# Weight maxima across the partitions on TensorE, later loads, and fewer, longer stack and z transfers

## The chip, the cores and the metric

One core of a Trainium2 chip runs the kernel. The metric is the device time of one execution in microseconds; the kernel before takes 705.09 us, the median of three runs (704.9 to 705.11).

## The reference

For a batch of 32 sequences of 256 tokens with 128 features, the reference computes a layer norm, linear attention with a second-order Taylor feature map, a projection and a residual, then a second norm, a choice of two of eight experts by the first token, both experts' two-layer GELU networks, and a second residual.

```python
q, k, v = x @ Wq, x @ Wk, x @ Wv                    # 16 heads, 16 features of q and k, 64 of v
A = tril(taylor_exp(q) @ taylor_exp(k).T)           # [1, x, x x^T], = ((s + 1)^2 + 1) / 2 of the score s
y = (A @ v) / (row sums of A + eps)
x = x + y.reshape(b, l, 1024) @ Wo
idx = top_k(x2[:, 0, :] @ Wr + br, 2)               # x2: the second norm of x
x = x + sum over the two experts (gelu(x2 @ W1 + b1) @ W2 + b2) / 2
```

## The kernel before

All weights stay on chip, and the 32 sequences, called batches below, run through a software pipeline written out by hand. `iterations` walks b from -2 to 34. In step b the kernel does the first norm of batch b + 2 (NORM), the projections of batch b + 1 (HEAD), the attention of batch b, the row sums of b - 1 (SUM), what follows attention for b - 2 (OUT), and the experts of b - 3 (EXP). The steps -2 to 4 and the last ones are written out, the others are a loop over two steps. The order on each engine is the order of its `run` function; semaphores join the engines.

**Weights.** Projections run in fp16 in two parts, so each of Wq, Wk and Wv is scaled by a power of two near its largest magnitude and split into a high part and a low part. `scale_weights` on VectorE waits for all three weights, takes the largest magnitude of each in each partition (line 570), lets GpSimd reduce these over the partitions (`partition_all_reduce`, line 454), and works out the powers of two (lines 574 to 585). `split_weights` makes the two parts for q and for k in step -2, before xT_lo is made, and for v in step -1 after the low parts of q and k.

**Projections to scores.** For q and for k, TensorE projects (line 837), ScalarE writes the high part (`high_part`, line 493), VectorE the low part (`low_part`, line 631), SyncE stores both to DRAM (`store_parts`, line 325) and reads them back in the row order that the scores need (`stack`, line 342): four transfers of 128 KB for q_stack and four for k_stack per batch. TensorE's `scores` of a batch waits for both. v is projected in four pieces (line 847), each copied out by ScalarE (line 498); the transpose of x for the next batch (line 824) and its copy xT_hi (line 558) come last in a step. Then `square(p)` on ScalarE (line 478) turns the scores of a pair of heads into attention, VectorE adds one, GpSimd masks.

**Row sums.** TensorE sums the rows (line 814), ScalarE copies them (line 517), SyncE reorders them (`sums`, line 351), VectorE inverts them to z, and z goes through DRAM (`z_dram`) into z_wide, where every head's 64 partitions get the same numbers (line 368). VectorE multiplies y by it (line 656), and TensorE projects (line 857).

**Other loads.** Wo, the experts' weights and the biases are fetched in seven transfers right behind the first inputs (lines 314 to 321). ScalarE halves b2 at step 0 (line 506), and TensorE waits for these loads at step 2. PSUM is held by ps_s (scores), ps_y and three banks ps_m in turn.

Of the kernel before, what the change touches and what calls it, by code (L numbers as in the profile page):

```python
# [39 lines left out]
P = 128  # L40
# [13 lines left out]
BANKS = 3  # L54
SAME_BANK = {"router": "down"}
# [102 lines left out]
def block_kernel(nc, x, wq, wk, wv, wo, wr, br, w1, b1, w2, b2, out):  # L158
# [20 lines left out]
    z_dram = nc.dram_tensor("inverse_sums", (PAIRS, 2, L), F32).ap()  # L179

    with ExitStack() as ctx:  # L181
# [22 lines left out]
        w_absmax = sb("w_absmax", [P, 3])  # L204
        w_max = sb("w_max", [P, 3])
        w_floor = sb("w_floor", [P, 3])
        w_pow2 = sb("w_pow2", [P, 3])
        w_inv = sb("w_inv", [P, 3])
        w_gain = sb("w_gain", [P, 3])
# [14 lines left out]
        qk_parts = sb("qk_parts_sb", [P, 2, QT, 2, L], F16)  # L224
# [34 lines left out]
        w_loaded = sem("w_loaded")  # L259
        rest_loaded = sem("rest_loaded")  # L260
        absmax_done = sem("absmax_done")
        wmax_done = sem("wmax_done")
        scale_step = sem("scale_step")
        w_hi_done = {c: sem(f"w_{c}_hi_done") for c in "qkv"}
# [37 lines left out]
        n_stack = 16 * 4  # L302
# [4 lines left out]
        def _(sp):  # L307

            sp.dma_start(x_in[0][:, :, :], x_v[0]).then_inc(x_loaded[0], 16)
            for name, w in (("q", wq), ("k", wk), ("v", wv)):  # L310
                lo, hi = w_cols[name]
                sp.dma_start(wqkv[:, lo:hi], w).then_inc(w_loaded, 16)
            sp.dma_start(x_in[1][:, :, :], x_v[1]).then_inc(x_loaded[1], 16)
            sp.dma_start(wo_sb[:, :, :], wo.rearrange("(c p) d -> p c d", p=P)).then_inc(rest_loaded, 16)
            sp.dma_start(w1_sb[:, :, :], w1.rearrange("e d f -> d e f")).then_inc(rest_loaded, 16)
            sp.dma_start(w2_sb[:, :, :], w2.rearrange("e f d -> f e d")).then_inc(rest_loaded, 16)
            sp.dma_start(b2_half[:, :, :], b2.unsqueeze(0).broadcast_to([P, E, D])).then_inc(rest_loaded, 16)
            sp.dma_start(wr_sb[:, :], wr).then_inc(rest_loaded, 16)
            sp.dma_start(br_sb[:, :], br.unsqueeze(0)).then_inc(rest_loaded, 16)
            with nc.allow_non_contiguous_dma(reason="a kilobyte of biases, once"):  # L320
                sp.dma_start(b1_sb[:, :], b1.rearrange("e f -> f e")).then_inc(rest_loaded, 16)
            def store_parts(b, n, c):
                reach_apart(sp, split_done[c], b + 2, w_loaded)
                reach_apart(sp, stacked[c], times(n_stack, b, 1), w_loaded)
# [19 lines left out]
            def run(it):  # L344
# [29 lines left out]
                if isinstance(b, int) and b == 1:  # L374
                    sp.dma_start(x_res[:, :, :], x_v[0]).then_inc(x_res_loaded, 16)
# [556 lines left out]
```

## Time and profile before

| | us |
|---|---|
| timed runs, median | 705.09 |
| profiled execution | 704.51 |
| its span, first to last instruction | 702.7 |
| TensorE busy | 652.1 (93%) |
| VectorE busy | 523.4 (74%) |
| ScalarE busy | 461.0 (66%) |
| GpSimd busy | 358.9 (51%) |

The rows below are of the one profiled execution; times count from the start of its span. PE is TensorE's matmul, PEld its weight load, DVE VectorE, ACT ScalarE, POOL GpSimd, SP SyncE. In brackets stands how long the engine had been idle before an instruction, and what ended that; "issue" means nothing that the profile shows.

### The profile page before, as it was taken

What the parts mean: (1) busy time and instruction counts of PE and PEld (TensorE: products, weight loads), DVE (VectorE), ACT (ScalarE), POOL (GpSimd) and SP (SyncE); (2) the same over time, 40 slices, a digit from 0 to 9 for tenths busy, and PEclk for the clock granted to TensorE, in tenths of its full rate; (3) what the DMA queues carried; (4) which work ended last, traced back from release to release, by engine and by line L of the source; (5) the groups of instructions that cost most, each with busy time, mean ns of one, the idle gap of its engine ahead of it and who ended that gap; (6) DMA issues with size and microseconds to landing.
All of it is one profiled execution on the core that took longest, in us unless ns stands there. A gap on an engine that the chain in (4) does not pass through costs nothing. (4 is left out here: it accounts for less than half of the span.)

```text
span 702.7 us, 18206 instructions
## 1 busy us (share of the span) xinstructions
PE 652.1 (93%) x5952; PEld 433.8 (62%) x5952; DVE 523.4 (74%) x1268; ACT 461.0 (66%) x739; POOL 358.9 (51%) x651
## 2 busy tenths in 40 slices
PE   0588999999999999999999999999999999999854
PEld 0244667666666676666666766666667666666553
DVE  3467878788787787787877878878778778777721
ACT  0568677666776776667767766677677666786410
POOL 1144655565545555555455555554655555655621
PEclk9999999999999999999999999999999999999986
DMA  6336666566666665566566656666666556665330
GB/s 180 102 109 168 167 159 163 137 151 148 160 147 158 159 158 146 140 150 159 145 158 159 158 143 147 142 163 144 158 158 157 147 143 147 161 138 138 77 76 15
DMA packets 119852, 100.78 MB, mean 143 GB/s; under 512 B 17938, under 2 KB 111378, under 8 KB 119826
## 3 DMA queue, kind: packets, MB, share of 16 engines
q1 hardware_dynamic: 119826, 100.44, 58.5%
q8 instruction: 15, 0.25, 0.1%
q14 instruction: 11, 0.09, 0.1%
HBM read 78.39 MB, written 21.50 MB: 142 GB/s over the span
## 5 line engine op out<-in xcount | busy, mean ns | idle before, releaser
L415 POOL TENSOR_SCALAR_AFFINE_SELECT a_sb<-a_sb 128x512 f32<-128x512 f32 x256 | 187.1, 731 | 187.4 <-DVE a_sb L619 187.4
L478 ACT ACTIVATE a_sb<-ps_s,t_scale 128x768 f32<-128x768 f32 x256 | 223.9, 908 | 82.3 <-PE ps_s L784 81.2
L619 DVE TENSOR_SCALAR a_sb<-a_sb 128x768 f32<-128x768 f32 x256 | 163.2, 638 | 55.7 <-ACT a_sb L478 55.1
L801 PE MATMUL ps_y<-a_sb,v_sb 128*64 128x256 f32 (+1 forms) x2048 | 195.3, 333 | 0.0
L801 PEld LDWEIGHTS ps_y<-a_sb,v_sb 128*64 128x64 f32 x2048 | 127.2, 137 | 57.4 <-issue 20.6
L857 PE MATMUL ps_m<-wo_sb,y_sb 128*128 128x128 f32 x1024 | 123.7, 279 | 0.4 <-DVE y_sb L656 0.4
L857 PEld LDWEIGHTS ps_m<-wo_sb,y_sb 128*128 128x128 f32 x1024 | 117.7, 193 | 6.2 <-issue 5.3
L486 ACT ACTIVATE y_sb<-ps_y 128x512 f32<-128x512 f32 x128 | 77.8, 608 | 35.6 <-PE ps_y L801 35.6
L656 DVE TENSOR_TENSOR y_sb<-z_wide,y_sb 128x512 f32<-128x512 f32 x128 | 95.9, 789 | 3.5 <-DMA z_wide<-inverse_sums 3.5
L625 DVE TENSOR_TENSOR a_sb<-a_sb 128x512 f32<-128x512 f32 x128 | 86.9, 679 | 0.5 <-POOL a_sb L415 0.5
L498 ACT ACTIVATE v_sb<-ps_m,v_scale 128x512 f32<-128x512 f32 x128 | 83.3, 711 | 5.3 <-PE ps_m L847 5.2
L631 DVE TENSOR_TENSOR qk_parts_sb<-ps_m,qk_parts_sb 128x512 f16<-128x512 f32 x64 | 43.9, 686 | 42.5 <-ACT qk_parts_sb L493 42.5
L781 PE MATMUL ps_s<-q_stack,k_stack 64*128 64x256 f16 x512 | 57.8, 274 | 9.2 <-ACT a_sb L478 4.3
L404 POOL TENSOR_SCALAR var<-mv 128x2 f32<-128x2 f32 x64 | 27.0, 422 | 71.1 <-DVE mv L640 67.5
L814 PE MATMUL ps_m<-a_sb,pick_group 128*32 128x512 f32 x512 | 61.8, 600 | 0.9 <-DVE a_sb L625 0.9
L406 POOL TENSOR_TENSOR rstd<-var,minus_half 128x2 f32<-128x2 f32 x64 | 53.0, 828 | 8.5
L781 PEld LDWEIGHTS ps_s<-q_stack,k_stack 64*128 64x128 f16 x512 | 25.3, 93 | 44.7 <-issue 34.4
L847 PE MATMUL ps_m<-w_hi,xT_hi 128*128 128x512 f16 x128 | 49.5, 387 | 3.5 <-DVE w_lo L603 3.5
L493 ACT ACTIVATE qk_parts_sb<-ps_m 128x512 f16<-128x512 f32 x64 | 38.1, 597 | 21.9 <-PE ps_m L837 19.8
L426 POOL COPY w_sel<-w_sb 128x128 f32 x64 | 20.4, 318 | 60.7 <-issue 60.7
L784 PE MATMUL ps_s<-q_stack,k_stack 64*128 64x128 f16 x512 | 49.6, 216 | 0.0
L847 PE MATMUL ps_m<-w_hi,xT_lo 128*128 128x512 f16 x128 | 49.3, 385 | 0.0
(67 smaller groups left out, 790.2 us busy)
## 6 DMA issues: line engine op xcount, KB each, us to landing
z_wide<-inverse_sums SPq DMA_DIRECT2D x64, 512.0 KB, 6.8
qk_parts<-qk_parts_sb SPq DMA_DIRECT2D x64, 256.0 KB, 2.3
q_stack<-qk_parts SPq DMA_DIRECT2D x128, 128.0 KB, 2.7
k_stack<-qk_parts SPq DMA_DIRECT2D x128, 128.0 KB, 2.7
x_in<-in_L_attn_hidden_states SPq DMA_DIRECT2D x32, 128.0 KB, 7.0
x_res<-in_L_attn_hidden_states SPq DMA_DIRECT2D x32, 128.0 KB, 6.7
out<-y_out SPq DMA_DIRECT2D x32, 128.0 KB, 3.4
w_sb<-in_L_ffn_W SPq DMA_DIRECT2D x2, 512.0 KB
```

What stands on the lines that cost most here:

```text
L415: pool.affine_select(out=blocks, in_=blocks, compare_op=ALU.is_ge, fill=0.0, base=0, pattern=[[0, 2], [0, 2], [1, P]], channel_multiplier= ...
L478: nc.scalar.activation(a_sb[par][:, p, :, P:P + HC], ps_s[p % 2][:, :, 0:HC], ACT.Square, bias=1.0, scale=t_scale[:, 0:1]).then_inc(square ...
L486: nc.scalar.activation(y_sb[side][:, 2 * g:2 * g + 2, :], ps_y[:, :, :], ACT.Copy).then_inc(y_copied[g], 1)
L498: nc.scalar.activation(v_sb[nxt][:, i // VC, (i % VC) * 512:(i % VC + 1) * 512], ps(f"v{i}")[:, :], ACT.Copy, scale=v_scale[:, 0:1]).then_ ...
L619: dve.tensor_scalar(part, part, 1.0, None, ALU.add).then_inc(one_added[p], 1)
L625: last = dve.tensor_tensor(part[:, :, 0:P], part[:, :, P:2 * P], part[:, :, 2 * P:3 * P], ALU.add)
L656: dve.tensor_tensor(part, z_wide[:, 2 * g:2 * g + 2, :], part, ALU.mult).then_inc(y_normed[g], 1)
L781: pe.matmul(ps[:, i, P:HC], k_stack[par][rows[i], p, P:2 * P], q_stack[par][rows[i], p, :], start=True, stop=True)
L801: last = pe.matmul(ps_y[i * DV:(i + 1) * DV, p % 2, 0:cols[1] - cols[0]], v_sb[side][:, t, h * DV:(h + 1) * DV], a_sb[side][:, p, i, cols[ ...
L814: last = pe.matmul(ps[TILE * g:TILE * (g + 1), :].rearrange("p (i c n) -> p i c n", i=2, n=P), pick_group[:, k, :], keys[:, :, 0::3, :], s ...
L847: last = pe.matmul(ps[:, :], xt[:, t * P:(t + 1) * P], w[:, cols], start=(n == 0), stop=(n == 2))
L857: last = pe.matmul(ps[:, t * D:(t + 1) * D], y_sb[par][:, p, c * P:(c + 1) * P], wo_sb[:, p, :], start=(p == 0), stop=(p == PAIRS - 1))
```

## The change

The maxima of q and k are reduced as soon as these two weights have landed, before xn is made, and that of v in the next step, between the low parts of q and k. Their way over the partitions is now TensorE's: a transpose of the column of maxima into two partitions, a reduction on VectorE, three small steps there, and a matmul with ones that spreads the powers of two to all partitions. Splitting k moves behind xT_lo. The seven other loads are issued in step 0 behind x_in, and halving b2 moves from step 0 to step 2. The parts of q and k lie in another order in DRAM and in the stacks, so that each stack takes two transfers of 64 rows of 4 KB, to every second partition, in place of four of 32 rows. z lies in DRAM with the two heads of a pair apart, so that each partition of z_wide reads one run of 8 KB in place of eight of 1 KB; the sums take two transfers in place of one to bring them into that order.

```diff
-    z_dram = nc.dram_tensor("inverse_sums", (PAIRS, 2, L), F32).ap()
+    z_dram = nc.dram_tensor("inverse_sums", (2, PAIRS, L), F32).ap()
...
-        n_stack = 16 * 4
+        n_stack = 16 * 2
...
             sp.dma_start(x_in[1][:, :, :], x_v[1]).then_inc(x_loaded[1], 16)
-            sp.dma_start(wo_sb[:, :, :], wo.rearrange("(c p) d -> p c d", p=P)).then_inc(rest_loaded, 16)
...
+            def load_rest():
+                sp.dma_start(wo_sb[:, :, :], wo.rearrange("(c p) d -> p c d", p=P)).then_inc(rest_loaded, 16)
+                sp.dma_start(wr_sb[:, :], wr).then_inc(rest_loaded, 16)
+                sp.dma_start(br_sb[:, :], br.unsqueeze(0)).then_inc(rest_loaded, 16)
...
+                    sp.dma_start(b1_sb[:, :], b1.rearrange("e f -> f e")).then_inc(rest_loaded, 16)
+                sp.dma_start(w1_sb[:, :, :], w1.rearrange("e d f -> d e f")).then_inc(rest_loaded, 16)
+                sp.dma_start(w2_sb[:, :, :], w2.rearrange("e f d -> f e d")).then_inc(rest_loaded, 16)
+                sp.dma_start(b2_half[:, :, :], b2.unsqueeze(0).broadcast_to([P, E, D])).then_inc(rest_loaded, 16)
...
-                sp.dma_start(parts_dram[n].rearrange("odd part d g n -> (d g) odd part n"),
+                sp.dma_start(parts_dram[n].rearrange("part odd d g n -> (d g) part odd n"),
                              qk_parts[:, n]).then_inc(parts_out[c], 16)
...
-                for odd in range(2):
-                    for a in range(2):
-                        rows = slice(odd * STACK + a * 2 * DK, odd * STACK + (a + 1) * 2 * DK)
...
+                for m in range(2):
+                    if c == "q":
+                        src = parts_dram[n].rearrange("part odd d g n -> (odd d) part (g n)")
+                        dst = q_stack[nxt][m::2]
+                    else:
+                        src = parts_dram[n, m].rearrange("odd d g n -> (odd d) (g n)").unsqueeze(1)
+                        src = src.broadcast_to([2 * DK, 2, PAIRS * L])
+                        dst = k_stack[nxt][m::2]
+                    sp.dma_start(dst.rearrange("p g n -> p (g n)"), src).then_inc(stacked[c], 16)
...
-                    sp.dma_start(sums[:, :], rowsum[0::COPIES, :].rearrange("g (c n) -> g c n", n=T * H)
-                                 ).then_inc(sums_loaded, 16)
+                    for i in range(2):
+                        sp.dma_start(sums[i * DV:(i + 1) * DV, :],
+                                     rowsum[0::COPIES, i * L:(i + 1) * L].rearrange("g (c n) -> g c n", n=T * H)
+                                     ).then_inc(sums_loaded, 16)
...
-                                     z_dram[:, i, :].unsqueeze(0).broadcast_to([DV, PAIRS, L])).then_inc(z_widened, 16)
+                                     z_dram[i].unsqueeze(0).broadcast_to([DV, PAIRS, L])).then_inc(z_widened, 16)
...
+                if isinstance(b, int) and b == 0:
+                    load_rest()
...
-                    pool.partition_all_reduce(w_max[:, :], w_absmax[:, :], P, bass.bass_isa.ReduceOp.max
-                                              ).then_inc(wmax_done, 1)
...
-                if b == 0:
+                if isinstance(b, int) and b == 2:
                     act.wait_ge(rest_loaded, 16 * 7)
...
+            def maxima(g):
+                for i, c in enumerate(WEIGHT_PAIRS[g]):
+                    dve.wait_ge(w_loaded[c], 16)
+                    lo, hi = w_cols[c]
+                    last = dve.tensor_reduce(w_absmax[:, g, i:i + 1], wqkv[:, lo:hi], AX_X, ALU.max, apply_absolute_value=True)
...
+            def scale_weights(g):
+                dve.wait_ge(top_across, g + 1)
+                dve.tensor_reduce(w_top[:, g:g + 1], ps_s[0][0:2, g, 0:P], AX_X, ALU.max).then_inc(top_step, 1)
...
+                dve.tensor_scalar(w_diag[:, g, :], ident[0:2, 0:2], w_top2[:, g:g + 1], None, ALU.mult
+                                  ).then_inc(top_step, 1)
+            def finish_scales(g):
+                dve.wait_ge(pow2_wide, g + 1)
+                dve.tensor_copy(w_pow2[:, g, :], ps_s[1][:, g, 0:2]).then_inc(scale_step, 1)
...
+                if b == -1:
+                    maxima(1)
                 if HEAD in it.parts:
                     low_part("k", 1)
...
                 if b == -1:
+                    scale_weights(1)
+                    finish_scales(1)
                     split_weights("v")
...
                 if b == -2:
-                    scale_weights()
+                    scale_weights(0)
+                    finish_scales(0)
                     split_weights("q")
-                    split_weights("k")
...
                     dve.tensor_tensor(xT_lo[:, :], ps("xT")[:, 0:L], xT_hi[:, :], ALU.subtract).then_inc(xT_split, 1)
+                if b == -2:
+                    split_weights("k")
...
+                def tops_across(g):
+                    pe.wait_ge(absmax_done, g + 1)
+                    pe.transpose(ps_s[0][0:2, g, 0:P], w_absmax[:, g, :], ident[:, :]).then_inc(top_across, 1)
+                def widen_powers(g):
+                    pe.wait_ge(top_step, 4 * g + 4)
+                    pe.matmul(ps_s[1][:, g, 0:2], ones_2[:, :], w_diag[:, g, :], start=True, stop=True
+                              ).then_inc(pow2_wide, 1)
+                if b == -2:
+                    tops_across(0)
...
+                    if b == -1 and g == 0:
+                        tops_across(1)
+                        widen_powers(1)
+                if b == -2:
+                    widen_powers(0)
```

## Rows read from the trace of the kernel before

**Rows 1.** Stretches: length, busy us (instructions) per engine, granted clock, DMA, GB/s.
```profile
24.10:30.60 6.50, 4.66 (x14) 1.81 (x15) 1.56 (x7) 3.97 (x6) 1.00 (x2) 0.74 0.61 182
...
43.80:61.50 17.70, 15.82 (x138) 8.41 (x138) 10.31 (x22) 12.56 (x19) 6.71 (x10) 0.90 0.35 100
...
162.00:262.00 100.00, 99.91 (x928) 66.83 (x926) 80.06 (x194) 71.14 (x114) 54.23 (x101) 1.00 0.62 152
```

**Rows 2.** Timeline, 0 to 18 us: start, length, engine, line, operation, [idle before <-releaser].
```profile
6.39 1.87 DVE L570 TENSOR_REDUCE w_absmax<-wqkv 128x1 f32<-128x256 f32 x3 [0.65 <-DMA wqkv<-in_L_attn_Wv]
...
13.83 0.17 DVE L574 TENSOR_SCALAR w_floor<-w_max 128x3 f32<-128x3 f32 x1 [5.56 <-POOL w_max L454]
...
14.23 0.18 DVE L579 RECIPROCAL w_inv<-w_pow 128x3 f32<-128x3 f32 x1
...
14.84 0.55 DVE L599 TENSOR_SCALAR w_hi<-wqkv,w_gain 128x128 f16<-128x128 f32 x2
...
16.11 0.55 DVE L599 TENSOR_SCALAR w_hi<-wqkv,w_gain 128x128 f16<-128x128 f32 x2
...
17.93 0.37 PE L837 MATMUL ps_m<-xT_hi,w_hi 128*128 128x256 f16 x1 [11.38 <-DVE xT_lo L742]
```

**Rows 3.** Timeline, 21 to 31 us, the path to the first scores.
```profile
21.93 0.74 DVE L599 TENSOR_SCALAR w_hi<-wqkv,w_gain 128x1024 f16<-128x1024 f32 x1
...
24.14 0.38 PE L847 MATMUL ps_m<-w_hi,xT_hi 128*128 128x512 f16 x1 [3.48 <-DVE w_lo L603]
...
29.20 0.38 ACT L558 ACTIVATE xT_hi<-ps_m 128x256 f16<-128x256 f32 x1
...
30.61 0.28 PE L781 MATMUL ps_s<-q_stack,k_stack 64*128 64x256 f16 x2 [1.81 <-DMA k_stack<-qk_parts]
...
30.98 1.69 ACT L478 ACTIVATE a_sb<-ps_s,t_scale 128x768 f32<-128x768 f32 x2 [0.47 <-PE ps_s L784]
```

**Rows 4.** Timeline of TensorE where batches 1 and 2 begin.
```profile
43.82 0.28 PE L781 MATMUL ps_s<-q_stack,k_stack 64*128 64x256 f16 x2 [1.83 <-issue]
...
61.54 0.28 PE L781 MATMUL ps_s<-q_stack,k_stack 64*128 64x256 f16 x2 [0.68 <-DMA k_stack<-qk_parts]
```

**Rows 5.** Timeline of SyncE's queue, 0 to 100 us: transfers issued.
```profile
1.79 0.43 SPq L312 DMA_DIRECT2D wqkv<-in_L_attn_Wk  x1
...
3.23 0.47 SPq L314 DMA_DIRECT2D wo_sb<-in_L_attn_Wo  x1
...
9.64 0.40 SPq L321 DMA_DIRECT2D b_sb<-in_L_ffn_b  x1
...
39.11 2.54 SPq L342 DMA_DIRECT2D k_stack<-qk_parts  x4
41.70 0.58 SPq L373 DMA_DIRECT2D x_in<-in_L_attn_hidden_states  x1
49.22 0.36 SPq L325 DMA_DIRECT2D qk_parts<-qk_parts_sb  x1
...
96.26 1.29 SPq L368 DMA_DIRECT2D z_wide<-inverse_sums  x2
```

**Rows 6.** Transfers issued from 0 to 32 us: KB each, us to landing.
```profile
wqkv<-in_L_attn_Wk SPq DMA_DIRECT2D x1, 128.0 KB, 3.0
```

**Rows 7.** The page's part 6, whole run: transfers, KB each, median us to landing.
```profile
z_wide<-inverse_sums SPq DMA_DIRECT2D x64, 512.0 KB, 6.8
qk_parts<-qk_parts_sb SPq DMA_DIRECT2D x64, 256.0 KB, 2.3
...
k_stack<-qk_parts SPq DMA_DIRECT2D x128, 128.0 KB, 2.7
```

**Rows 8.** TensorE's small fp32 work: timeline of x's transpose; line 871, min/median/max ns.
```profile
5.89 0.66 PE L824 MATMUL ps_m<-ident,xn 128*128 128x128 f32 x2 [5.89 <-DVE xn L647]
...
L871 PE MATMUL ps_m<-wr_sb,x2T x64: 169/170/172, 80.9 to 691.5; 128*1 128x8 f32 x64
```

**Rows 9.** Timeline of VectorE in a full batch, where z_wide is used.
```profile
106.10 1.72 DVE L656 TENSOR_TENSOR y_sb<-z_wide,y_sb 128x512 f32<-128x512 f32 x2
```

More of the change, by code:

```diff
@@ L54 @@
 BANKS = 3
+WEIGHT_PAIRS = ("qk", "v")
 SAME_BANK = {"router": "down"}
@@ L203, in block_kernel @@
         minus_half = sb("minus_half", [P, T])
[L204 to L209, printed above, removed]
+        ones_2 = sb("ones_2", [2, P])
+        w_absmax = sb("w_absmax", [P, 2, 2])
+        w_top = sb("w_top", [2, 2])
+        w_floor = sb("w_floor", [2, 2])
+        w_top2 = sb("w_top2", [2, 2])
+        w_diag = sb("w_diag", [2, 2, 2])
+        w_pow2 = sb("w_pow2", [P, 2, 2])
+        w_inv = sb("w_inv", [P, 2, 2])
+        w_gain = sb("w_gain", [P, 2, 2])
         v_scale = sb("v_scale", [P, 1])
@@ L326, in store_parts @@
                              qk_parts[:, n]).then_inc(parts_out[c], 16)
             def stack(b, n, c, nxt):
[L329 to L342 removed]
+                reach_apart(sp, parts_out[c], times(16, b, 2), w_loaded["q"])
@@ L588, in split_weights @@
             def split_weights(c):
-                i = "qkv".index(c)
+                g = 0 if c in "qk" else 1
+                i = WEIGHT_PAIRS[g].index(c)
+                gain = w_gain[:, g, i:i + 1]
                 lo, hi = w_cols[c]
                 halves = [(w_hi[:, lo:hi], w_lo[:, lo:hi], wqkv[:, lo:hi])]
-                if c != "v":
+                if c in "qk":
                     heads, lows = (w[:, lo:hi].rearrange("p (odd d g) -> p odd d g", odd=2, d=DK) for w in (w_hi, w_lo))
@@ L597, in split_weights @@
                     halves = [(heads[:, odd], lows[:, odd], by_pair[:, odd]) for odd in range(2)]
+                dve.wait_ge(gains_done, g + 1)
                 for head, low, w in halves:
-                    last = dve.tensor_scalar(head, w, w_gain[:, i:i + 1], None, ALU.mult)
+                    last = dve.tensor_scalar(head, w, gain, None, ALU.mult)
                 last.then_inc(w_hi_done[c], 1)
@@ L602, in split_weights @@
                 for head, low, w in halves:
-                    last = dve.scalar_tensor_tensor(low, w, w_gain[:, i:i + 1], head, ALU.mult, ALU.subtract)
+                    last = dve.scalar_tensor_tensor(low, w, gain, head, ALU.mult, ALU.subtract)
                 last.then_inc(w_split[c], 1)
@@ L680, in run @@
                     moments(x_in[par], bn1, bn1_done, mv1, mv1_done, b + 3)
+                if b == -2:
+                    maxima(0)
                 if it.attends:
```

112 lines of the change are left out of this document (52 added, 60 removed).

## The prediction

> **What bounds the kernel now.** I read the stretches first, then TensorE's rows at the start, then SyncE's. The stretch from 162 to 262 us shows TensorE busy for 99.91 of 100 us at the full granted clock [rows 1]. A batch there is bound by TensorE, and the change puts no matmul into the loop and takes none out. Nothing is to be won there, unless a transfer becomes so late that TensorE waits. The time that can move lies before the loop is full, and three places show it. The first is the chain to the first projection. The three weight maxima end at 8.26 us (6.39 + 1.87), VectorE then stands for 5.56 us behind GpSimd's reduction over the partitions, and the first matmul of q starts only at 17.93 us [rows 2]. The second is the chain to the first scores: at 30.61 us TensorE has waited 1.81 us for k_stack [rows 3], whose four issues take about 2.54 us of SyncE (the next batch's, at 39.11 us [rows 5]). The third is the beginning of batches 1 and 2: TensorE stands for 1.83 us before 43.82 us and for 0.68 us before 61.54 us [rows 4]. The second wait names k_stack. The first names "issue", but the four k_stack transfers are issued from 39.11 to 41.65 us [rows 5], the last of them at 41.0, and with the 2.7 us to landing [rows 7] it arrives at 43.7 us. That wait is k_stack's too.
>
> **The profiled execution** took 704.51 us, 1.81 us more than its span of 702.7 us, and the median of the three timed runs is 705.09 us, 0.58 us above it. I take the gain in the span off the median.
>
> **Weights q and k.** Removed: the wait for Wv ahead of the maxima, and GpSimd's reduction. Wk lands at 4.8 us (issued at 1.79 [rows 5], 3.0 us to landing [rows 6]). The three reductions over 1536 columns took 1.87 us [rows 2], 1.22 ns per column, so 256 columns take 0.31 us and the maxima of q and k are there at 5.1 us. Added on TensorE, ahead of the transpose of x: a transpose of two columns. Its price lies between the 0.17 us of the smallest fp32 matmul and the 0.33 us of one 128-column transpose (0.66 for two) [rows 8]. Either way it ends before VectorE is done with xn, which now releases TensorE at 5.89 us [rows 8], so it costs nothing; with its cover gone it would cost 0.33 us. From 5.9 us VectorE reduces 128 PSUM columns (0.16 us by the rate above, no row has this from PSUM; I take 0.3, bounds 0.15 and 0.6), and does three small steps at 0.20 us each (13.83 to 14.23 is two of them [rows 2]), which ends at 6.8 us. The widening matmul is 0.17 us [rows 8], with a crossing to TensorE and one back. No row shows such a crossing alone; the 0.55 us left between 16.11 and 17.93 us, after 1.27 us for split_weights("k"), hold one of them and all of xT_lo [rows 2], so it lies between 0 and 0.55, and I take 0.1, which gives 7.2 us. A copy out of PSUM at 0.2 us, and then what 14.23 to 14.84 us holds, the reciprocal and four small steps, 0.61 us [rows 2]: 8.0 us. Splitting q takes 1.27 us (14.84 to 16.11). Splitting k, equally long, moves behind xT_lo and goes on beside TensorE's work on q, at no cost; if it were uncovered it would cost 1.27 us. So q starts at 8.0 + 1.27 + 0.55 = 9.8 us in place of 17.93, 8.1 us sooner.
>
> The row says 5.56 us for GpSimd's crossing, and the route above, with all its steps, takes 2.9 us from 5.1 to 8.0 us. The Trainium skill speaks against the change here: the page GPSIMD Engine Reference, section 4.1 "Engine selection", wants a reduction along the partitions on GpSimd. By that rule the new route would be no shorter than the old one, which is the third rival below.
>
> **Weights v.** This half gets longer. Its maximum now stands in VectorE's queue between the low parts of q and k, at 1.25 us for 1024 columns, and the low part of k, its store, and k_stack are queued behind it. VectorE waits there for ScalarE for a part of that, so the delay lies between 0 and 1.25 us; I take 0.7. Before, v's split began 4.0 us after q's first matmul (17.93 to 21.93 [rows 2, 3]). Now at 9.8 + 4.0 + 0.7 = 14.5 us a second crossing begins: 0.3 + 0.6 + 0.1 + 0.17 + 0.1 + 0.2 + 0.4 = 1.9 us. From the split's start to the first matmul of v took 2.21 us (21.93 to 24.14 [rows 3]), so v starts at 18.6 us in place of 24.14, only 5.5 us sooner.
>
> **The first scores.** From v's first matmul to the end of xT_hi on ScalarE took 5.44 us (24.14 to 29.58 [rows 3]), which gives 24.1 us. Before, square(0) followed at 30.98 us, because scores waited for k_stack. Now k's parts are stored at 14.5 us and land 2.3 us later [rows 7]. Two k_stack issues at 0.64 us (a quarter of 2.54 [rows 5]) put the second at 17.4 us, and 2.7 us to landing [rows 7] make 20.1 us. A transfer now carries 256 KB; if each issue and each landing doubled it would be 23.4 us, which is still about when TensorE comes free. So v, not k_stack, is late next. square(0) starts at 24.1 in place of 30.98 us: **6.9 us** gained. The b2 halving, which lay in the 1.4 us between 29.58 and 30.98 [rows 3], moves to the start of batch 2, where square(0) and square(1) queue behind it. There TensorE has the weighted values of the batch before, q, and the row sums to do before it needs them, so I cost it at nothing, and at 1.4 us if that cover fails.
>
> **Batches 1 and 2.** Four issues fewer bring k_stack 2.5 us forward (two of q, two of k, 0.64 each), more than the 1.83 and the 0.68 us that TensorE waits [rows 4]: **1.8 and 0.7 us**. From 43.8 to 61.5 us the granted clock averages 0.90 [rows 1], that is 3.5 us at 1.2 GHz in place of 2.4, which costs half of it, 1.75 us. TensorE had just stood for 1.83 us. I take the fall to go with that pause: **1.75 us**, the least certain term, with bounds 0 and 1.75.
>
> **The moved loads.** Seven issues, from 3.23 to 10.04 us [rows 5], leave the start, where nothing waited for them, and follow x_in in batch 0. SyncE is idle there from 42.28 to 49.22 us [rows 5], 6.9 us, against 6.8 us of issues. Fewer stack issues start them 2.5 us sooner, and the gains of batch 1 want the next store 3.5 us sooner, so that store is about 1 us late. Before k_stack of that batch SyncE waits for the row sums anyway, and that hides it: 0, with 1 to 3 us if the transfers themselves are in the way.
>
> **z and the sums.** One more issue for the sums stands ahead of the store of k. z_wide's second issue started at 96.9 us, and with 6.8 us to landing [rows 5, 7] it is there at 103.7; VectorE takes it up at 106.10 [rows 9]. Nothing is gained, and nothing lost while it stays within that.
>
> **Sum:** 6.9 + 1.8 + 0.7 + 1.75 = 11.1 us, and 705.09 - 11.1 = **694.0 us**.
>
> **Rivals.** First: the clock falls anyway. It also averaged 0.74 from 24.1 to 30.6 us [rows 1], 3.4 us at 1.2 GHz, after TensorE had stood for 3.48 us [rows 3]. Now TensorE stands for about 6 us ahead of v, but for two small operations. TensorE was busy for 4.66 us there; if the other 1.3 us had run at 1.2 GHz too, they would have taken 2.6. So a slow v adds up to 1.3 us and a fall that stays in batch 1 adds 1.75: 695.3 to 697.1 us. For it: a longer pause than before. Against it: batch 0 then follows v without the 1.81 us pause. The Trainium skill, page TensorE: Matmul & The Clock Gate, Part 1 "The HAM clock gate", says that the slow clock is the resting state and that work releases it. By that rule v starts slow; the trace agrees so far as 24.1 to 30.6 us goes, at 0.74.
>
> Second: the loads stand in the way of batch 1. Some 2 MB go through the same queue as the store of q, the sums and k_stack. If they hold these up for 3 us, that comes back as a wait before batch 2, and the time is 697 us.
>
> Third: the new crossing is as slow as the old one. With 5.56 us for each, q starts at 5.1 + 5.56 + 1.0 + 1.27 + 0.55 = 13.5 us, v's split at 18.2 + 5.56 + 0.8 = 24.6 and v at 26.8 us, 2.6 us later than now. Square(0) is at 32.2 us, 1.3 us late, and with 2.5 us back from k_stack the kernel takes 704 us. Against it stands every duration above, none over 0.35 us.
>
> Fourth, slower than before: z_wide in runs of 8 KB. Each transfer has 64 runs in place of 512. Were that slower, z_wide would be late in every batch. Its second issue moves 1.3 us forward, to 95.6 us, so it may take 10.5 us where it takes 6.8 [rows 5, 7, 9]; beyond that VectorE's product and then the output projection wait. The gain of 11.1 us is used up where each of 31 batches loses 0.36 us, at 10.9 us to landing. At twice today's 6.8 us, 13.6, the loss would be 3.1 x 31 = 96 us and the time 790 us. Fewer, longer runs of the same bytes speak against it.
>
> **How the numbers follow.** The forecast has 0.57, the clock 0.30, the loads 0.07, the slow crossing 0.02, z_wide 0.03, and 0.01 goes to mishaps that leave the time as it is. The low end is the forecast with v's projection at full clock (half of 3.4 us, 1.7 less) and the delay behind v's maximum at 0.2 in place of 0.7 us, 691.8. The high end takes in the clock and most of the loads, 697.5. A difference under 0.2% (1.4 us) can't be told from none for this kernel. Faster has 0.94, same 0.03, slower 0.03.
>
> **What would show it.** Right: q's first matmul near 9.8 us, v's near 18.6, square(0) near 24.1 with TensorE going straight from the transpose of x into scores; no wait for k_stack before batches 1 and 2; a granted clock near 1 in batch 1; the loop as before. Wrong: TensorE waiting for k_stack at the first scores, clock rows at 0.5 in batch 1, or waits for z_wide in the loop.

## The result, and the profile after

The changed kernel takes 697.37 us, the median of four runs (695.53 to 699.17), beside 705.0 us for the kernel before on the same chip: a ratio of 0.9894 (0.9866 to 0.9922), faster by 7.5 us. Measured again on another chip the ratio was 0.9902 (0.9886 to 0.9919). The forecast was a gain of 11.1 us. On the base of 705.09 us the ratio gives 697.6 us, 3.6 above the forecast and just over the upper end of its range.

The profiled execution took 699.17 us with a span (first to last instruction) of 697.0 us, and was the longest of the four; 2.17 us lie outside the span, 1.81 before. The stretches that answer to [rows 1], TensorE alone (length, busy us and instructions, granted clock, DMA share, GB/s), the second now reaching from batch 1's first scores to batch 2's:

```profile
24.10:30.60 6.50, 4.18 (x45) 1.00 0.28 84
35.66:53.13 17.47, 14.25 (x138) 1.00 0.75 219
162.00:262.00 100.00, 99.91 (x930) 1.00 0.59 152
```

The loop is what it was. Batch 1 runs at the full granted clock (0.90 before), yet the stretch is hardly shorter than the 17.7 us of [rows 1, 4]: its last 2.01 us are a wait, shown below. Next the path to the first scores, which answers to [rows 2, 3, 8] (timeline, 2 to 25 us, VectorE, TensorE and ScalarE):

```profile
3.76 0.71 DVE L581 TENSOR_REDUCE w_absmax<-wqkv 128x1 f32<-128x256 f32 x2
...
7.60 0.16 DVE L614 TENSOR_SCALAR w_gain<-w_inv 128x2 f32<-128x2 f32 x1
...
4.62 0.37 PE L936 MATMUL ps_s<-ident,w_absmax 128*2 128x128 f32 x1 [4.62 <-DVE w_absmax L581]
...
9.63 0.37 PE L875 MATMUL ps_m<-xT_hi,w_hi 128*128 128x256 f16 x1 [2.59 <-DVE xT_lo L778]
13.62 0.27 PE L936 MATMUL ps_s<-ident,w_absmax 128*2 128x128 f32 x1 [1.27 <-DVE w_absmax L583]
...
18.30 0.59 PE L885 MATMUL ps_m<-w_hi,xT_hi 128*128 128x512 f16 x1 [2.91 <-DVE w_lo L633]
...
23.41 0.28 PE L819 MATMUL ps_s<-q_stack,k_stack 64*128 64x256 f16 x2
...
24.21 1.70 ACT L487 ACTIVATE a_sb<-ps_s,t_scale 128x768 f32<-128x768 f32 x2
```

q starts at 9.63 us (forecast 9.8), v at 18.30 (18.6), square(0) at 24.21 (24.1; 30.98 before), and the first scores wait for nothing. Where batches 1 and 2 begin, the answer to [rows 4], with the first y of batch 2:

```profile
35.66 0.29 PE L819 MATMUL ps_s<-q_stack,k_stack 64*128 64x256 f16 x2 [0.29 <-issue]
...
53.13 0.28 PE L819 MATMUL ps_s<-q_stack,k_stack 64*128 64x256 f16 x2 [2.01 <-DMA k_stack<-qk_parts]
53.57 2.83 PE L839 MATMUL ps_y<-a_sb,v_sb 128*64 128x256 f32 x16
```

The wait before batch 1 fell from 1.83 to 0.29 us, the one before batch 2 grew from 0.68 to 2.01 us. Behind it the same 16 matmuls that take 1.52 us elsewhere took 2.83: the granted clock was 0.50 (1.2 GHz) from 54 to 56 us. SyncE's queue says why k_stack was late (it answers to [rows 5]):

```profile
33.13 0.47 SPq L324 DMA_DIRECT2D wo_sb<-in_L_attn_Wo  x1
...
38.54 0.58 SPq L331 DMA_DIRECT2D b_half<-in_L_ffn_b  x1
39.86 0.37 SPq L336 DMA_DIRECT2D qk_parts<-qk_parts_sb  x1
40.92 1.38 SPq L361 DMA_DIRECT2D sums<-rowsum  x2
42.41 0.39 SPq L336 DMA_DIRECT2D qk_parts<-qk_parts_sb  x1
47.16 1.22 SPq L351 DMA_DIRECT2D q_stack<-qk_parts  x2
48.43 0.57 SPq L372 DMA_DIRECT2D inverse_sums<-z  x1
49.04 1.16 SPq L351 DMA_DIRECT2D k_stack<-qk_parts  x2
```

q's store went out at 39.86 us, and q_stack, which reads it back, only at 47.16. The transfers issued from 39 to 43 us show the two stores landing after 6.3 us in the median, k's after 5.4 and q's after 7.2 (2.3 in [rows 7]; x, KB each, median us to landing). 39.86 + 7.2 is 47.06, just when q_stack goes out:

```profile
b_half<-in_L_ffn_b SPq DMA_DIRECT2D x1, 512.0 KB
qk_parts<-qk_parts_sb SPq DMA_DIRECT2D x2, 256.0 KB, 6.3
```

**Where the gain went.** I follow three marks in the span: scores of batch 4 begin (101.44 us before, 93.77 after), TensorE's last wait of 1.22 us for a square in the last batch (the loop's end, 656.57 us before and 649.96 after), and the end of the span. To the first mark the changed kernel is 7.67 us ahead, from there to the second it takes 556.19 in place of 555.13 us, and to the end 47.04 in place of 46.13. 7.67 - 1.06 - 0.91 = 5.70 us, which is 702.7 - 697.0. A second profile of the changed kernel had 9.30 - 0.58 - 1.02 = 7.70 us. In three profiles of the kernel before the first mark lies at 100.79 to 101.84 us, so single marks carry about 1 us. All of the forecast's terms lie ahead of the first mark. So two things are to be explained: why it is not 11.1 there, and what the later stretches lose.

### The profile page after: what moved, and what is told of

Same layout as the page of the kernel before. It is cut to its first block and busy times, and to the rows that moved or that the text cites. A ratio compares the mean times of both kernels' runs of the same rounds, so it can differ in the third digit from the quotient of the medians.

```text
span 697.0 us, 18121 instructions
## 1 busy us (share of the span) xinstructions
PE 654.8 (94%) x5958; PEld 436.0 (63%) x5958; DVE 523.4 (75%) x1279; ACT 460.4 (66%) x739; POOL 355.6 (51%) x651
## 5 line engine op out<-in xcount | busy, mean ns | idle before, releaser
L885 PE MATMUL ps_m<-w_lo,xT_hi 128*128 128x512 f16 x128 | 49.4, 386 | 0.0
```

What stands on the lines that cost most here:

```text
L885: last = pe.matmul(ps[:, :], xt[:, t * P:(t + 1) * P], w[:, cols], start=(n == 0), stop=(n == 2))
```

## The experiments

Each ratio is of four to six runs to the kernel before on the same chip, and the intervals are about 0.2% wide to either side (1.4 us), so that a difference of 1 us between two kernels rests on the traces. The marks are of one profile each. The main theory (A) was that the seven moved transfers delay the stores of batch 1's step; the rivals were the stacks and z themselves (B) and chance (C). "Normalise held" is explained further down: VectorE's product of z_wide and y waits there for GpSimd. A dash is no wait. All the marks, in us:

| kernel | ratio (95%) | wait before batch 1 / 2 | batch 4 begins | from there to the last square wait | to the end |
|---|---|---|---|---|---|
| before | 1 | 1.83 / 0.68 | 101.44 | 555.13 | 46.13 |
| changed | 0.9894 (0.9866 to 0.9922) | 0.29 / 2.01 | 93.77 | 556.19 | 47.04 |
| changed, again | 0.9902 (0.9886 to 0.9919) | - / 1.13 | 92.14 | 555.71 | 47.15 |
| loads at the start | 0.9874 (0.9854 to 0.9893) | 0.38 / - | 91.28 | 556.12 | 47.10 |
| loads at the start, again | 0.9876 (0.9852 to 0.9899) | - / - | 90.88 | 556.20 | 47.12 |
| loads in step -1 | 0.9894 (0.9875 to 0.9913) | 1.80 / 1.72 | 93.25 | 556.14 | 47.01 |
| k_stack ahead of z | 0.9891 (0.9871 to 0.9911) | 0.25 / 1.53 | 94.10 | 556.25 | 46.75 |
| loads at the start, k_stack ahead of z | 0.9877 (0.9861 to 0.9893) | - / - | 90.47 | 556.12 | 47.91 |
| eight stack transfers | 0.9944 (0.9930 to 0.9959) | 2.33 / 3.69 | 98.03 | 555.78 | 46.79 |
| eight stack transfers, loads at the start | 0.9900 (0.9880 to 0.9920) | 0.66 / 0.83 | 93.95 | 556.29 | 47.16 |
| the maxima alone | 0.9914 (0.9900 to 0.9928) | 2.46 / 0.52 | 95.40 | 555.17 | 47.13 |
| crossing on GpSimd | 0.9939 (0.9918 to 0.9960) | - / 1.47 | 96.99 | 556.28 | 47.13 |
| z undone | 0.9903 (0.9884 to 0.9922) | - / 2.06 | 93.13 | 555.21 | 46.86 |
| z undone, again | 0.9883 (0.9865 to 0.9901) | - / 1.97 | 92.74 | 556.28 | 47.18 |
| loads at the start, k_stack ahead of z, z undone | 0.9877 (0.9856 to 0.9897) | 0.17 / - | 90.63 | 556.07 | 46.20 |
| normalise held | 0.9844 (0.9825 to 0.9862) | - / 1.17 | 91.79 | 555.10 | 45.31 |
| loads at the start, k_stack ahead of z, normalise held | 0.9838 (0.9818 to 0.9858) | - / - | 91.04 | 555.17 | 44.19 |
| before, normalise held | 0.9943 (0.9922 to 0.9963) | 1.98 / 0.84 | 102.54 | 555.10 | 44.16 |

### The seven transfers

Issued behind the second x_in again, as before the change:

```diff
+            load_rest()
...
-                if isinstance(b, int) and b == 0:
-                    load_rest()
```

> The changed kernel with one part undone: the seven transfers of the experts' weights and Wo are issued at the start again, right behind the second x_in, as before the change. Theory A (the seven transfers, issued from 33.1 to 39.1 us in the changed kernel, stand in the queues ahead of batch 1's stores; q_stack waits for its store until 47.16 us, k_stack for batch 2 lands 2.0 us late, and the pause lowers TensorE's clock for some 3 us afterwards, 1.4 us more): the wait of 2.01 us before scores of batch 2 is gone, scores of batch 2 at about 51 us instead of 53.13, the clock does not fall at 54 us, and the time is about 694, 3.4 us below the changed kernel, unless the transfers delay the weights of the start, which would show in q's first matmul (9.63 us). Rival B (the bigger stack transfers, the two issues for z or the store of the sums make k_stack late by themselves): the wait stays at about 2 us and the time at about 697.4. Rival C (only the phases of the clock from run to run): wait and time vary without relation to the transfers.

The timeline of SyncE and of TensorE in that kernel:

```profile
40.02 0.37 SPq L338 DMA_DIRECT2D qk_parts<-qk_parts_sb  x1
...
42.67 0.38 SPq L338 DMA_DIRECT2D qk_parts<-qk_parts_sb  x1
43.15 1.22 SPq L353 DMA_DIRECT2D q_stack<-qk_parts  x2
46.70 0.34 SPq L374 DMA_DIRECT2D inverse_sums<-z  x1
47.09 1.36 SPq L353 DMA_DIRECT2D k_stack<-qk_parts  x2
...
9.59 0.37 PE L875 MATMUL ps_m<-xT_hi,w_hi 128*128 128x256 f16 x1 [2.59 <-DVE xT_lo L778]
...
51.31 0.28 PE L819 MATMUL ps_s<-q_stack,k_stack 64*128 64x256 f16 x2
```

The store goes out at the same time (40.02 us), q_stack follows the next store at once, the wait before batch 2 is gone, and the start pays nothing (q at 9.59 us). Batch 4 begins 2.5 us sooner than in the changed kernel's first profile. The stores landed after 2.2 us. So it is the data of the seven transfers, not their 6 us of issues, that costs: from 37 to 42 us the DMA engines are 0.95 busy with them and 0.17 without. In all eight profiles with these transfers in step 0, q's store lands after 5.2 to 7.2 us, and q_stack goes out within 0.1 us of that. The time moved less than theory A said, 0.9874 in place of 0.984: 1.3 to 2.0 us against the two measurements of the changed kernel, whose intervals overlap with this one. A repeat:

> The first experiment once more (the changed kernel with the seven transfers at the start), beside the others on one chip. Theory A: ratio 0.9874 again, within 0.001, no wait for k_stack before batch 2. Rival: 0.989 to 0.990, the changed kernel's own, if the first reading came from the chip.

It gave 0.9876 and no wait. The changed kernel, measured on another chip, had its wait again, though shorter (1.13 us):

> The changed kernel, unaltered, so that the kernels of this group are compared with it on one chip. All theories: a ratio to the kernel before of 0.9894, within its interval of 0.9866 to 0.9922. If the wait of 2.01 us for k_stack before batch 2 comes from the seven transfers (theory A), it is there again at about the same size; if it was a matter of that one run (rival C), it is not.

One step earlier (`b == -1` in the condition):

> The changed kernel with the seven transfers issued one step earlier, in the step of the projections of batch 0 behind its x_in, where SyncE stood without an issue from 18.2 to 27.2 us. Theory A (the seven transfers of batch 0's step delay k_stack of batch 2): the wait of 2.01 us before scores of batch 2 is gone, no fall of the clock behind it, time about 694; if the transfers now stand ahead of batch 1's x_in or k_stack instead, a wait of 1 to 2 us before batch 1 and 695 to 696. Rival B (the stack transfers or z's issues themselves): wait of 2 us before batch 2 as it is, 697.4.

That moves the trouble. Batch 1 now waits 1.80 us, as theory A allowed, since its q_stack goes out at 30.67 us in place of 29.32, behind a store among the seven. Batch 2 still waits 1.72 us, as B had it, although q_stack was not held there: its k_stack took 3.4 to 4.7 us to land, beside z_wide. So a late batch 1 is enough for a late k_stack, and this kernel doesn't part A from B by itself.

```diff
                     stack(b, 0, "q", nxt)
+                    stack(b, 1, "k", nxt)
...
-                if HEAD in it.parts:
-                    stack(b, 1, "k", nxt)
```

> The changed kernel (the seven transfers in batch 0's step) with k_stack issued ahead of z's store on SyncE. In the changed kernel q_stack was issued at 47.16 us, behind a store of q that took 7 us to land among the seven transfers, z at 48.43 and k_stack at 49.04. Theory A (the store's late landing is the cause): k_stack moves ahead of z by one issue, 0.6 us, so the wait before batch 2 stays at 0.5 to 1.4 us; the ratio is 0.988 to 0.990. Theory D (the place behind z is the cause): the wait before batch 2 is gone and the ratio is that of the transfers at the start, 0.9875.

The wait before batch 2 stays at 1.53 us, so the place behind z is not the cause and theory A stands. z_wide in turn came later: TensorE's output projection (Wo) of batch 0 waited 0.65 and 0.49 us for y. With the transfers at the start the same edit changed nothing that can be measured:

> The seven transfers at the start again (as in the first experiment, which gave 0.9874) and k_stack issued ahead of z's store on SyncE, not behind it. With the transfers at the start k_stack was issued at 47.09 us, behind the issue of z at 46.70, which waits for VectorE's reciprocal; scores of batch 2 then began at 51.31 without a wait. Theory D (z's place on SyncE holds k_stack back in the first batches, and the seven transfers only made it worse): k_stack is issued at about 45 us, 2 us earlier, and the margin before batch 2 grows, yet there is no wait left to remove: time 0.987 to 0.9875. Rival: z_wide falls behind instead and the normalisation waits for it in every step: slower by up to 1 us a step, 0.99 and above.

The four ratios with the transfers at the start (0.9874 to 0.9877) all lie below the six with them in step 0 or -1 (0.9883 to 0.9903), kernels with z undone among both, those with the hold, eight stack transfers or the crossing on GpSimd left aside: by their means 1.3 us. Batch 4 here begins at 90.47 us, 10.97 us ahead of the kernel before, which is almost the forecast's whole sum; 0.9877 is 8.7 us, so some 2 us of it are lost later.

### The stack transfers

The loop over `odd` and `a` of the kernel before, with four transfers of 32 rows for each stack, put back into `stack`, and `n_stack = 16 * 4`.

> The changed kernel with four transfers of 128 KB for each stack again, eight a batch, instead of two of 256 KB. The prediction's step: with eight, k_stack for batch 1 is issued at about 32.1 to 34.7 us instead of 31.30 to 32.46 and lands 2 us later, so that the wait before scores of batch 1 (1.8 us in the kernel before, 0.29 in the changed one) is back, and with it a fall of TensorE's clock in batch 1 (1.75 us in the kernel before); the time is 2 to 3.5 us above the changed kernel, 0.992 to 0.9945 of the kernel before. Rival: the four transfers land faster each (2.7 us against 3.3 in the traces) and cost only SyncE's own time; the wait before batch 1 stays under 0.5 us and the time as it is, 0.9894.

2.33 us before batch 1 and 3.69 before batch 2, and 3.0 to 3.5 us in the time: the step holds. The clock did not follow it everywhere, it stayed at 1.00 in batch 1 and fell (0.52 from 58 to 60 us) in batch 2. With the loads at the start:

> The seven transfers at the start and four transfers of 128 KB for each stack, eight a batch; against the first experiment (0.9874) this undoes only the size of the stack transfers. The prediction's step (1.8 us before batch 1, 0.7 before batch 2, and a fall of the clock in batch 1 for 1.75 us): 2.5 to 4.3 us above the first experiment, ratio 0.991 to 0.9935. Rival, from the kernel with the maxima alone (0.9914): 2.8 us, of which z is none, ratio 0.9914. Second rival: the stacks' share is below 1 us, ratio 0.9885.

0.9900, which is 1.7 to 1.8 us above the kernel that differs only in this, and batch 4 begins 2.7 to 3.1 us later. The waits before batches 1 and 2 are 0.66 and 0.83 us, and the first scores wait for k_stack, too, for 1.25 us. By the trace the step is as large as its forecast without the clock (2.5 us), by time about two thirds of that, and these two intervals overlap as well. The kernel with the maxima alone (loads, stacks and z as before):

> The changed maxima alone (TensorE crossing, Wq and Wk first, Wv second), with the other three parts undone: the seven transfers at the start, four transfers for each stack, z in 1 KB runs with one transfer of the sums. The prediction's steps: the start gives its 6.9 us; the waits for k_stack before batches 1 and 2 (1.8 and 0.7 us) and the clock's fall in batch 1 stay as in the kernel before: 698.1 on a base of 705, ratio 0.9902. Rival: the eight transfers of the stacks, now issued closer to the start, come later against scores than before (waits of 2 to 4 us before batch 1), ratio 0.992 to 0.995.

0.9914, which is 6.1 us; the trace is 6.04 us ahead at batch 4. The wait before batch 1 grew to 2.46 us, since scores now come sooner and eight transfers do not.

### The crossing

`partition_all_reduce` in place of the transposes and matmuls, for both groups; the order q and k first is kept.

> The changed kernel with the maxima of the weights crossing the partitions on GpSimd (partition_all_reduce, as before the change) in place of the transposes and the matmul against ones on TensorE; the order Wq and Wk first, Wv second is kept. In the changed kernel q's first matmul starts at 9.63 us and v's at 18.30. Theory of the rows (an all-reduce on GpSimd takes 5.56 us where the TensorE route takes about 2.9): q's first matmul about 3 us later, at 12 to 13 us; v's at 21 to 25 us, and square of batch 0 at 27 to 31 us instead of 24.21; time 700 to 704. Rival (the crossing is no longer what sets the start once Wq and Wk come first, and TensorE's route only frees GpSimd): q's first matmul within 1 us of 9.63 and the time at 697.4. The Trainium skill (GPSIMD Engine Reference, section 4.1 Engine selection) puts reductions over partitions on GpSimd; by that rule this kernel would be no slower than the changed one.

The timelines of GpSimd, VectorE and TensorE:

```profile
4.31 0.73 POOL L422 TENSOR_TENSOR rstd<-var,minus_half 128x2 f32<-128x2 f32 x1
10.81 0.37 POOL L473 PARTITION_ALL_REDUCE w_max<-w_absmax  x1 [5.77 <-issue]
18.01 0.36 POOL L465 PARTITION_ALL_REDUCE w_max<-w_absmax  x1 [6.83 <-DVE w_absmax L593]
25.86 0.24 POOL L420 TENSOR_SCALAR var<-mv 128x2 f32<-128x2 f32 x1 [7.50 <-issue]
...
21.80 0.25 DVE L673 BATCH_NORM_AGGREGATE mv<-bn 128x2 f32<-128x6 f32 x2
...
13.98 0.37 PE L878 MATMUL ps_m<-xT_hi,w_hi 128*128 128x256 f16 x1 [7.50 <-DVE xT_lo L781]
21.51 0.58 PE L888 MATMUL ps_m<-w_hi,xT_hi 128*128 128x512 f16 x1 [4.82 <-DVE w_lo L636]
27.79 0.42 PE L865 MATMUL ps_m<-ident,xn 128*128 128x128 f32 x2 [1.40 <-DVE xn L680]
```

TensorE's crossing is worth 4.35 us at q, 3.2 at v and 2.6 to 3.2 us in the time (intervals of 1.4 us and more on either side). But the price that the prediction read off [rows 2], 5.56 us, is paid once: the second all-reduce is over 0.5 us after its maximum. GpSimd stands once more behind it: its next ordinary instruction begins at 25.86 us though the input is there at 22.05, and xn and TensorE wait for that. The Trainium skill (GPSIMD Engine Reference, section 2.1 Instruction dispatch) tells of some 6 us for loading code on the first call of a loaded kernel; the first 5.77 us agree with that, but no run here shows what GpSimd does in them. Section 4.1 Engine selection of the same page, by which the third rival of the prediction went, wants GpSimd for a reduction along the partitions; for a few columns used twice that does not hold here.

### z, and the end of the loop

With the layout, the single transfer of the sums and the counts of `sums_loaded` of the kernel before:

> The changed kernel with z kept in memory as before the change (1 KB runs, one transfer of the sums). Theory T for the tail: with z_wide in 8 KB runs the last normalisation of VectorE starts earlier and lies beside GpSimd's picks of the experts, which stretches them, and TensorE waits 0.96 us for b_sel; with z undone that wait is gone again, and the last normalisation waits about 1 us for z_wide as before, time about 1 us below the changed kernel (696.4). Theory A: the k_stack wait before batch 2 stays at 1.5 to 2 us. Rival B (the store of the sums in two and z's issue make k_stack late): the wait before batch 2 falls under 1 us and the time to 694. Rival: z in 1 KB runs makes the loop wait for z_wide where nothing covers it, 1 to 2 us slower than the changed kernel.

The stretch to the last square wait went from 556.19 back to 555.21 us, as theory T said, yet the time did not fall. There VectorE's product waited 0.5 us for z_wide. Put on top of the two edits above, the same undoing did not even shorten the stretch:

> The seven transfers at the start, k_stack ahead of z on SyncE, and z as before the change (1 KB runs, one transfer of the sums). Theory T (z in 8 KB runs costs about 1 us at the end of the loop, where VectorE's normalisation then lies beside GpSimd's picks; both kernels with z undone showed no wait for b_sel there): scores of batch 4 at about 90.5 to 91 us as without z undone, the wait of 1.04 us for b_sel in the last steps gone, ratio 0.986 to 0.9865. Rival: z_wide then comes later in the first batches and the normalisation waits for it (0.9 us, as with z undone alone): ratio 0.9875 and no gain.

556.07 us. The same kernel as in the first of these two, run again, then had 556.28:

> The changed kernel with z undone, once more, beside the kernel before with the hold: ratio 0.9903 again, within 0.001 (an interval of its own from the first time, 0.9884 to 0.9922). If z in 8 KB runs is worth something, this kernel is slower than the changed one (0.9894 to 0.9902); if it costs, faster.

0.9883 in place of 0.9903, a spread of 1.4 us for one kernel. So z's layout isn't what decides, and theory T falls as it stood; nor is z worth anything that can be measured. (The fourth rival, z_wide slower in 8 KB runs, did not come about: its median to landing is 6.6 us, 6.8 in [rows 7].) What the stretches of 556 us have in common is a wait of TensorE behind GpSimd's four picks, the copies of the chosen experts' first weights and biases (w_sel and b_sel). First the kernel before, GpSimd and VectorE in the last but one step of attention:

```profile
645.05 0.43 POOL L426 COPY w_sel<-w_sb 128x128 f32 x1 [1.51 <-issue]
645.43 0.18 POOL L427 COPY b_sel<-b_sb 128x1 f32 x1
...
646.42 2.95 DVE L656 TENSOR_TENSOR y_sb<-z_wide,y_sb 128x512 f32<-128x512 f32 x4 [1.08 <-DMA z_wide<-inverse_sums]
```

Then the changed kernel, VectorE, GpSimd and TensorE in the same step:

```profile
637.56 2.67 DVE L686 TENSOR_TENSOR y_sb<-z_wide,y_sb 128x512 f32<-128x512 f32 x4
...
637.37 0.42 POOL L440 COPY w_sel<-w_sb 128x128 f32 x1 [1.52 <-issue]
637.74 0.65 POOL L441 COPY b_sel<-b_sb 128x1 f32 x1
638.32 0.77 POOL L440 COPY w_sel<-w_sb 128x128 f32 x1
639.04 0.64 POOL L441 COPY b_sel<-b_sb 128x1 f32 x1
...
639.83 1.10 PE L916 MATMUL ps_m<-x2T,w_sel 128*128 128x256 f32 x4 [1.04 <-POOL b_sel L441]
```

VectorE's normalisation, the product of z_wide and y, no longer waits for z_wide, which now comes in time, and so it lies beside the four picks. Copying one column, 0.18 us in the kernel before at this place, takes 0.65. The Trainium skill (SBUF — State Buffer, "Who interferes with whom") says that a VectorE instruction with two SBUF inputs and a GpSimd instruction that reads SBUF exclude each other, and that the later one waits for the whole instruction; the multiplication of z_wide and y is one of those, and a column that takes as long as one such multiplication (2.67 / 4 = 0.67 us) agrees. A direct trial, the hold: one wait more on VectorE, behind the picks:

```diff
                 if OUT in it.parts:
+                    if EXP in it.parts:
+                        reach(dve, up_picked, b - 2)
                     normalise(0)
```

> The changed kernel with one wait added: in steps with an experts' part VectorE's first normalisation waits until GpSimd has picked the up weights (four copies). In the changed kernel's last attention step the normalisation started without a wait for z_wide, 0.2 us after the first pick, the four picks took 2.3 us in all instead of 0.9, and TensorE waited 1.04 us for b_sel; with z undone the wait was gone in one kernel (normalisation 0.48 us late behind z_wide) and not in another (z_wide early, no wait, picks long). Theory T2 (what counts is whether the normalisation overlaps the picks, not z's layout): the four picks take 0.9 us, the wait of 1.04 us is gone, and the loop from batch 4 to the last scores takes 555.2 us instead of 556.2; the time is 1 us below the changed kernel, ratio 0.988. Rival: the held normalisation makes Wo late in each step of the loop, and the loop is longer than 556.2 us. Rival: the picks stay long beside other VectorE work, and nothing changes.

```profile
635.37 0.43 POOL L440 COPY w_sel<-w_sb 128x128 f32 x1 [1.52 <-issue]
635.74 0.18 POOL L441 COPY b_sel<-b_sb 128x1 f32 x1
635.86 0.29 POOL L440 COPY w_sel<-w_sb 128x128 f32 x1
636.10 0.18 POOL L441 COPY b_sel<-b_sb 128x1 f32 x1
...
636.31 3.34 DVE L686 TENSOR_TENSOR y_sb<-z_wide,y_sb 128x512 f32<-128x512 f32 x4 [0.67 <-POOL b_sel L441]
...
636.72 1.13 PE L918 MATMUL ps_m<-x2T,w_sel 128*128 128x256 f32 x4
```

The picks are short again, TensorE doesn't wait, and the stretch is 555.10 us. The two other kernels with the hold have 555.17 and 555.10. The time fell by more than the 1 us expected, to 0.9844, 3.5 to 4.1 us. Two more such places near the end explain a part: TensorE's wait of 0.86 us for b_sel at 658.28 us is gone, and one of 4.21 became 3.24, which with the 1.04 makes 2.9 us. With the loads at the start and k_stack ahead of z:

> The seven transfers at the start, k_stack ahead of z on SyncE, and the normalisation held behind the up picks. Without the hold this kernel reached scores of batch 4 at 90.47 us, 10.97 before the kernel before, and then took 556.12 us to the last scores. Theory T2: 555.1 us for the latter, the span 1 us below 694.5, ratio 0.9862. Rival: the hold costs in the loop, ratio 0.9877 and above.

693.38 us beside 705.51, ratio 0.9838, the lowest here, though not to be told apart from 0.9844. With the hold in, the loads at the start and k_stack ahead of z are thus worth 0.4 us by the ratios and 0.75 us at batch 4, less than without it. In the kernel with the hold alone q's store landed after 5.2 us, the soonest of the eight. How much of that the kernel before had to gain, too:

> The kernel before with the one added wait alone: VectorE's first normalisation held behind GpSimd's up picks in steps with an experts' part. In the kernel before TensorE waited for b_sel 0.96 us in the last attention step but one stretch later (b_sel copies of 0.65 us there), 4.22 us where the hold made it 3.24, and not at all where the changed kernel waited 1.04. Theory T2: two of the three overlaps are the kernel's own and one is new with the change; the hold takes 1.9 us off here (ratio 0.9973) against 2.9 off the changed kernel. Rival: the hold gives 3.5 to 4 us here too (ratio 0.9945), and the third overlap has nothing to do with the change.

Its trace says 1.97 us (46.13 to 44.16 at the end, nothing in the loop), as theory T2 had it; its time says 0.9943, 4.0 us with an interval of 2.6 to 5.5, which speaks for the rival. (The median spans of the two kernels on that chip, 703.7 and 701.0 us, are 2.7 us apart.) By the times, then, the hold is worth as much to the kernel before as to the changed one (3.5 to 4.1 us), and the 1.04 us of the overlap shown above, the one that comes with the change, are shown by traces alone. Last, two more profiles of the kernel before, one run each:

> The kernel before, profiled once more. The question is the end: from the last wait for a square to the end of the span the first profile took 46.13 us, the changed kernel and eleven of its variants 46.2 to 47.9, most 47.1, with TensorE at the lower clock for other stretches of it. Theory P (the end's clock phases vary from run to run, whatever the kernel): here 46.2 to 48 us. Rival (the change made the end longer): 46.1 again.

> The kernel before, profiled a third time, with the same question: theory P wants another value between 46 and 48 us for the end, the rival 46.1.

47.30 and 46.14 us: the end differs by 1.2 us between executions of one kernel, so the 0.91 us that the first pair of profiles shows there cannot be laid to the change.

## Why the prediction was wrong, and where it was right

**The start** was right at its marks: q 9.63 for 9.8, v 18.30 for 18.6, square(0) 24.21 for 24.1 us. The 6.9 us came as 6.8, and the maxima alone gave 6.1 us in the time. Some of the terms were off and made up for each other, which is luck: the maxima of q and k were done at 4.47 us in place of 5.1, and the way from them to the gains took 3.3 us in place of 2.9 (for v 2.5 in place of 1.9). TensorE shows no wait for the b2 halving at its new place (52.13 us). The price for the old crossing in the third rival, twice 5.56 us, was wrong: the second takes 0.5. Of the first rival, the clock, v's half came in part: v's matmuls ran 0.43 us apart, half the speed of those at 30 us (0.22), nearly all the way, and took 4.8 us to the transpose behind them, 4.3 before; batch 1's half did not come. (In the kernel before v did not start slow: its first matmuls came 0.21 and 0.28 us apart, the next 0.43.)

**Batches 1 and 2** held with the loads out of the way. With these at the start (three kernels) batch 0 to batch 1 took 0.9 to 1.3 us less (forecast 1.8; there ScalarE's squares come next), batch 1 to batch 2 2.2 to 2.3 us less (forecast 0.7 + 1.75), and batch 4 began 10.2 to 11.0 us sooner (forecast 11.1). The clock's fall in batch 1 vanished. But that it goes with the pause alone, as I took it to, is not shown: in four profiles without the change (one with the hold) pauses of 1.83 to 2.11 us before batch 1 were each followed by a fall, and so were pauses of 2.01, 2.46 and 3.69 us in changed kernels, while others of 1.80 to 2.33 us were not.

**The moved loads are the step that failed**, and the largest part of the miss that the runs can place. "Before k_stack of that batch SyncE waits for the row sums anyway, and that hides it: 0". SyncE's slots were counted rightly, the store was issued 4.2 us after scores of batch 1 began in place of 5.4, not even late. What was missed is that it lands beside 2 MB of other data, after 7.2 us in place of 2.3, and that q_stack and then k_stack wait for that landing. Cost: a wait of 1.1 to 2.0 us before batch 2 and, in one profile, a fall of the clock behind it (1.3 us on 16 matmuls); 1.3 to 2.0 us in the time without the hold, 0.4 with it. The second rival described just this, and had a chance of 0.07. That its 697 us is right to 1 us is partly luck: it wants 3 us from the loads, and the rest was lost elsewhere. The bound of "1 to 3 us if the transfers themselves are in the way" stood beside the term. The term counted the issues, 6.8 us, and not the data: at the 241 GB/s of 37 to 42 us, 2 MB take 8 to 9 us by my estimate.

**z: "Nothing is gained, and nothing lost"** missed too, in the trace. z_wide coming earlier does cost, as it lets VectorE run into GpSimd's picks: the stretch is 0.6 to 1.2 us longer in all but one of the profiles with fewer stack transfers or the new z, the held ones aside. That the overlap does it is shown by the hold; in the times the 1 us by itself can't be told from nothing.

**What stays open:** with the loads at the start the changed kernel is still 2 us short of the forecast. The overlap (1.0 to 1.1 us), 0.1 to 0.9 of the sum itself, and 0.35 us outside the span would make it up, but each is smaller than the interval of a measurement. The last goes with the maxima, a cost that the prediction did not have: 2.14 to 2.20 us lie outside the span in all five runs with the maxima alone, 1.71 to 1.78 in all six with the crossing on GpSimd; the kernel before has 1.74 to 1.84 in most of its runs. Why is not shown. Also open is why the hold gains 4 us in the times of the kernel before and 2 in its trace.

## What to carry to other kernels

A transfer moved off the start still has to run somewhere: ask for the DMA engines' share where it lands and for the round trips through DRAM that it then shares the queues with, not only for free issue slots. Where an operand arrives earlier, look at what the engine that waited for it will now run beside. A wait that keeps two engines off each other's operands can pay for itself: here one gave 3.5 to 4.1 us by the times, and 2.0 to 2.9 us can be seen in the traces.

## What the runs showed that I had not expected

GpSimd's first all-reduce costs VectorE 5.5 us of standing, the second is over 0.5 us after its input, and the next ordinary instruction comes 3.8 us after its own. Beside VectorE's product of two SBUF tiles a one-column GpSimd copy takes 0.65 us in place of 0.18. TensorE's v matmuls at 18 to 23 us come 0.43 us apart both where the granted clock reads 0.50 (the changed kernel's first profile) and where it reads 1.00 (its second), while the nine at 30 to 32 us come 0.22 apart; so a granted clock of 1.00 does not by itself say that matmuls run at their fastest there.
